# A graph layer with recurrent windows and attention: loads, norms, leaky maximum, mask and exponents moved between engines

**Profiler page.** One profiled execution on the slowest core, in us unless ns is written; L12 is line 12 of the kernel. 1 busy time (PEld: TensorE's weight loads), 2 busy tenths in 40 slices (PEclk: granted clock), 3 DMA queues, 4 the chain that ended last, 5 costly groups with the idle time before them and its releaser, 6 DMA issues.

```text
span 732.4 us, 13939 instructions
## 1 busy us (share of the span) xinstructions
PE 708.4 (97%) x4666; PEld 639.8 (87%) x4666; DVE 669.5 (91%) x1920; ACT 574.6 (78%) x1253; POOL 166.5 (23%) x296
## 2 busy tenths in 40 slices
...
GB/s 268 31 30 1 1 58 92 84 59 116 58 157 84 51 159 70 148 59 105 99 72 131 73 131 58 134 98 59 135 68 166 67 71 104 59 141 120 58 30 57
DMA packets 88950, 65.24 MB, mean 89 GB/s; under 512 B 4784, under 2 KB 82992, under 8 KB 88880
## 3 DMA queue, kind: packets, MB, share of 16 engines
...
## 4 chain that ended last, share of the span: by engine, by line
PE 70%; DVE 14%; ACT 7%; DMA 3%; issue 3%; POOL 2%; SPq 2%; DVEq 0%; POOLq 0%; ACTq 0%
PE ps_a L502 6%; PE ps_b L502 6%; PE ps_b L514 6%; PE ps_b L503 5%; PE ps_a L514 5%; PE ps_a L503 5%; PE ps_b L441 3%; PE ps_a L527 3%; PE ps_a L528 3%; PE ps_a L535 3%; PE ps_b L527 3%; PE ps_b L535 3%; PE ps_b L528 3%; PE ps_a L441 2%; PE ps_b L464 2%
## 5 line engine op out<-in xcount | busy, mean ns | idle before, releaser
L621 ACT ACTIVATE gates_a<-ps_a,bias 128x256 f32<-128x256 f32 (+2 forms) x312 | 156.9, 563 | 51.5 <-PE ps_a L535 44.0
L621 ACT ACTIVATE gates_b<-ps_b,bias 128x256 f32<-128x256 f32 (+2 forms) x312 | 156.5, 563 | 21.3 <-PE ps_b L535 14.4
L502 PE MATMUL ps_a<-h_hi_a,W_hi 128*128 128x256 f32 (+2 forms) x312 | 106.5, 352 | 1.6 <-ACT h_hi_a L611 1.1
L502 PE MATMUL ps_b<-h_hi_b,W_hi 128*128 128x256 f32 (+2 forms) x312 | 106.9, 355 | 0.5 <-DVE h_lo_b L714 0.4
L503 PE MATMUL ps_a<-h_hi_a,W_lo 128*128 128x256 f32 (+2 forms) x312 | 99.8, 329 | 0.0
L503 PE MATMUL ps_b<-h_hi_b,W_lo 128*128 128x256 f32 (+2 forms) x312 | 99.0, 329 | 0.0
L514 PE MATMUL ps_b<-h_lo_b,W_hi 128*128 128x256 f32 (+2 forms) x312 | 73.3, 331 | 0.0
L514 PE MATMUL ps_a<-h_lo_a,W_hi 128*128 128x256 f32 (+2 forms) x312 | 73.1, 330 | 0.0
L502 PEld LDWEIGHTS ps_a<-h_hi_a,W_hi 128*128 128x128 f32 x312 | 58.7, 188 | 10.3 <-ACT h_hi_a L611 1.8
L627 ACT ACTIVATE gates_b<-cell_b 128x512 f32<-128x512 f32 (+2 forms) x88 | 45.7, 520 | 26.4 <-DVE cell_b L746 23.5
L502 PEld LDWEIGHTS ps_b<-h_hi_b,W_hi 128*128 128x128 f32 x312 | 59.1, 189 | 7.9 <-issue 2.2
...
## 6 DMA issues: line engine op xcount, KB each, us to landing
...
```

The lines of the kernel that those rows point to most:

```text
L502: mm(ps, W_hi[:, p - 1, 0, c], x_hi, start=True, stop=False)
L621: nc.scalar.activation(S.gate[scratch(k)][:, gate, 0:w], S.ps[b.bank][:, 0:w], ACT.Tanh, bias=bias[:, c:c + 1], scale=1.0 if gate == G els ...
```

**Timings so far.**

| | us |
|---|---|
| median of three runs | 735.09 (733.91 to 735.53) |
| the profiled execution, its own time | 734.68 |
| its span in the profile | 732.4 |
| TensorE busy in the span | 708.4 (97%) |
| VectorE busy | 669.5 (91%) |
| ScalarE busy | 574.6 (78%) |
| GpSimd busy | 166.5 (23%) |

**Task.**

```python
h = jnp.maximum(_layernorm(x, axis=-1), 0.0)          # x: 128 batches of 128 x 128, fp32
# first layer: two graph convolutions, then LSTMs over windows of 1, 2, 3 and 4 rows
h = relu(einsum('ts,bsh->bth', adj, h @ Wg0 + bg0))
h = relu(einsum('ts,bsh->bth', adj, h @ Wg1 + bg1))
for p in range(1, 5):                                 # each pass works on what the pass before wrote
    nw = T // p
    wins = h[:, :nw * p, :].reshape(B * nw, p, H)
    last = lstm_last(Wih[p-1], Whh[p-1], bih[p-1], bhh[p-1], wins)
    h = h.at[:, arange(nw) * p + (p - 1), :].set(last.reshape(B, nw, H))
x = x + h
# second layer: attention on the graph
h = jnp.maximum(_layernorm(x, axis=-1), 0.0)
Wh = einsum('bnf,fo->bno', h, W)
e = (Wh @ a1)[:, :, None] + (Wh @ a2)[:, None, :]
e = where(e >= 0, e, 0.2 * e)
e = where(adj[None] == 0, -inf, e)
return x + einsum('bij,bjo->bio', softmax(e, axis=-1), Wh)
```

**Patch.** The first load of B is split in three (two batches, two, four); the LSTM weights are requested only after A's x has landed, and the late constants after B's first half. In the first and last round VectorE computes var + eps and the shift, and GpSimd the power alone; in the last round's second norm VectorE also makes two of each four batches, and the Relu moves to the emptying of V. In the spreading rounds ScalarE adds the own score and takes the leaky maximum in one Prelu for each batch (before: two VectorE instructions for each half). The rows for the maxima come back by a plain transfer, and VectorE adds the mask before it reduces. In the last round VectorE subtracts the maximum and ScalarE takes the exponent of a half at once (before: one exponent for each batch, with a bias). Products of ones run on TensorE ahead of the work, two before the first constant and two after. The three order lists are new: the steps are the same but stand in another order.

```diff
+WARM_BEFORE, WARM_AFTER = 2, 2
...
 START = {
-    "B": """n.0 n.1 n.4 bias.0 n.2 n.6 n.3 n.8 bias.1 n.5 n.7 n.9 U.0 H.0 bias.4 bias.2 split.1 U.1 M.0 H.1 split.2
+    "B": """n.0 n.1 n.4 n.6 n.8 bias.3 bias.2 bias.0 n.2 n.3 n.5 n.7 U.0 n.9 H.0 bias.1 bias.4 U.1 M.0 split.1 H.1
...
+        def at_edge(g):
+            return g in (0, ROUNDS - 1)
+        def shares(N, S, g):
+            return g == ROUNDS - 1 and N is S.norm[1]
...
-        def act_norm(act, N, g, piece):
+        def act_norm(act, S, N, g, piece):
...
-                for b in range(h * BB, (h + 1) * BB):
+                for b in range(h * BB, h * BB + 2 if shares(N, S, g) else (h + 1) * BB):
...
-                empty(half(S.hT, k), ACT.Copy)
+                empty(half(S.hT, k), ACT.Relu)
...
-                act.wait_ge(S.top_ready, g * 2 + k + 1)
+            elif kind == "leaky" and spreads(g):
+                act.wait_ge(S.rows_in, (g + 1) * 16)
                 for b in range(k * BB, (k + 1) * BB):
                     c = slice(b * P, (b + 1) * P)
-                    last = nc.scalar.activation(S.prob[:, c], S.prob[:, c], ACT.Exp, bias=S.top[:, b:b + 1])
-                last.then_inc(S.exp_ready, 1)
+                    last = nc.scalar.activation(S.prob[:, c], S.prob[:, c], ACT.Prelu, bias=S.WhX[:, b, S2:S2 + 1],
+                                                alpha=ALPHA)
+                last.then_inc(S.leaky_ready, 1)
+            elif kind == "exp":
+                act.wait_ge(S.lowered, g * 2 + k + 1)
+                nc.scalar.activation(half(S.prob, k), half(S.prob, k), ACT.Exp).then_inc(S.exp_ready, 1)
...
+                if at_edge(g):
+                    c = slice(h * BB, (h + 1) * BB)
+                    dve.wait_ge(N.moments_ready, 2 * g + h + 1)
+                    nc.vector.tensor_scalar(N.var[:, c], N.mv[:, c, 1], EPS, None, ALU.add).then_inc(N.var_ready, 1)
+            elif piece in (8, 9) and at_edge(g):
...
+                nc.vector.scalar_tensor_tensor(N.shift[:, c], N.mv[:, c, 0], -1.0, N.rstd[:, c], ALU.mult, ALU.mult)\
+                    .then_inc(N.shift_ready, 1)
+                if shares(N, S, g):
...
+                    for b in range(h * BB + 2, (h + 1) * BB):
+                        c = slice(b * P, (b + 1) * P)
+                        last = nc.vector.tensor_scalar(N.y[:, c], N.x[:, c], N.rstd[:, b:b + 1], N.shift[:, b:b + 1],
+                                                       ALU.mult, ALU.add)
+                    last.then_inc(S.shared, 1)
...
-                    nc.vector.tensor_tensor(s, s, second, ALU.add).then_inc(S.scored, 1)
...
                     dve.wait_ge(S.others_in, (g + 1) * 16)
+                    nc.vector.tensor_tensor(by_batch(s, BB), by_batch(s, BB), mask[:, :].unsqueeze(1)
+                                            .to_broadcast([P, BB, P]), ALU.add).then_inc(S.others_masked, 1)
+                    dve.wait_ge(S.others_masked, g * 2 + k + 1)
...
+                    dve.wait_ge(S.top_ready, g * 2 + k + 1)
+                    nc.vector.tensor_tensor(by_batch(s, BB), by_batch(s, BB), S.top[:, k * BB:(k + 1) * BB].unsqueeze(2)
+                                            .to_broadcast([P, BB, P]), ALU.add).then_inc(S.lowered, 1)
...
+            if piece in (6, 7) and at_edge(g):
...
+                nc.gpsimd.tensor_tensor(N.rstd[:, c], N.var[:, c], neg_half[:, c], ALU.pow).then_inc(N.rstd_ready, 1)
...
-            for S in (B, A):
-                load_norm(sp, S, 0, 0, BB, S.x_first_in)
-                load_norm(sp, S, 0, BB, GB)
+            load_norm(sp, B, 0, 0, 2, B.x_first_in)
+            load_norm(sp, B, 0, 2, BB, B.x_second_in)
+            load_norm(sp, B, 0, BB, GB)
+            load_norm(sp, A, 0, 0, BB, A.x_first_in)
+            load_norm(sp, A, 0, BB, GB)
+
+            sp.wait_ge(A.x_norm_in, 16)
...
+            act.wait_ge(B.x_second_in, 16)
             act.dma_start(late_sb[:, :], late).then_inc(late_in, 16)
...
+            def warm_up(products):
+                for _ in range(products):
+                    nc.tensor.matmul(by_batch(A.ps[NBANK - 1][:, :], BB), ones[:, :],
+                                     ones[:, :].unsqueeze(1).to_broadcast([P, BB, P]), start=True, stop=True)
+
+            warm_up(WARM_BEFORE)
             pe.wait_ge(early_in, 16)
             nc.tensor.matmul(A.ps[0][:, 0:P], ones[:, :], adjT_sb, start=True, stop=True).then_inc(prep_mm, 1)
...
             pe.wait_ge(diag_ready, 1)
+            warm_up(WARM_AFTER)
             walk(pe, pe_item)
```

More of the change, by code:

```diff
@@ L75 @@
-    "B": """n.0 n.1 n.4 bias.0 n.2 n.6 n.3 n.8 bias.1 n.5 n.7 n.9 U.0 H.0 bias.4 bias.2 split.1 U.1 M.0 H.1 split.2
[L76 to L84, removed]
+    "A": """n.0 n.1 n.4 n.6 n.8 n.2 n.3 n.5 n.7 U.0 n.9 H.0 U.1 M.0 R.0 r.0 H.1 load.0+1 g.0 o.0 M.1 i.0 n.0+1 n.1+1
+        R.1 t.0 r.1 w.0 o.1 n.2+1 g.1 h.0 l.0 i.1 t.1 w.1 h.1 l.1 o.2 n.3+1 g.2 i.2 t.2 w.2 h.2 n.4+1 l.2 n.6+1
+        x.3 g.3 q.3 n.5+1 f.3 i.3 c.3 t.3 o.3 w.3 h.3 l.3 g.4 o.4 x.5 i.4 t.4 w.4 h.4 n.8+1 l.4 n.7+1 g.5 q.5
+        i.5 n.9+1 o.5 f.5 c.5 t.5 w.5 h.5 l.5 x.6 q.6 g.6 f.6 o.6 i.6 c.6 t.6 w.6 h.6 l.6 g.7 i.7 o.7 t.7 w.7
+        h.7 l.7 x.8 g.8 q.8 o.8 i.8 f.8 x.9 c.8 t.8 w.8 h.8 l.8 o.9 g.9 q.9 i.9 f.9 c.9 load.0+2 t.9 w.9 x.10
+        h.9 l.9 g.10 f.10 q.10 i.10 o.10 c.10 t.10 w.10 T.0 T.1 res.0+1""".split(),
@@ new lines @@
+    "B": """n.0 n.1 n.4 n.6 n.8 bias.3 bias.2 bias.0 n.2 n.3 n.5 n.7 U.0 n.9 H.0 bias.1 bias.4 U.1 M.0 split.1 H.1
+        load.0+1 n.0+1 n.1+1 R.0 n.4+1 n.6+1 r.0 M.1 n.2+1 n.3+1 split.2 g.0 R.1 i.0 r.1 split.3 split.4 g.1 t.0
+        i.1 t.1 o.0 w.0 o.1 w.1 h.0 n.8+1 h.1 l.0 l.1 g.2 n.5+1 o.2 i.2 t.2 w.2 x.3 h.2 n.7+1 n.9+1 l.2 g.3 f.3
+        q.3 i.3 o.3 c.3 t.3 U.0+1 w.3 h.3 U.1+1 l.3 g.4 o.4 i.4 H.0+1 t.4 w.4 h.4 x.5 load.0+2 l.4 g.5 o.5 q.5
+        f.5 i.5 c.5 t.5 w.5 h.5 l.5 x.6 g.6 q.6 f.6 i.6 o.6 c.6 t.6 w.6 h.6 l.6 g.7 H.1+1 o.7 i.7 t.7 M.0+1 w.7
+        h.7 l.7 x.8 g.8 q.8 o.8 i.8 f.8 x.9 c.8 t.8 w.8 h.8 l.8 q.9 g.9 o.9 i.9 f.9 c.9 t.9 w.9 x.10 h.9 l.9
+        g.10 f.10 q.10 i.10 R.0+1 o.10 c.10 t.10 r.0+1 w.10 T.0 M.1+1 T.1 g.0+1 R.1+1 o.0+1 r.1+1 m.0 m.1 g.1+1
+        i.0+1 t.0+1 o.1+1 i.1+1 t.1+1 w.0+1 m.4 m.6 w.1+1 m.2 h.0+1 m.8 h.1+1 l.0+1 l.1+1 m.3 g.2+1 m.5 o.2+1
+        m.7 V.0 i.2+1 t.2+1 m.9 w.2+1 h.2+1 x.3+1 l.2+1 g.3+1 f.3+1 q.3+1 i.3+1 o.3+1 W.0 V.1 c.3+1 t.3+1 w.3+1
+        h.3+1 W.1 l.3+1 g.4+1 W.2 o.4+1 res.0+1 i.4+1 x.5+1 turn.0 t.4+1 w.4+1 rows.0""".split(),
@@ L85 @@
 }
 LOOP = {
[L87 to L103, removed]
+    "A": """U.0 m.0-1 m.1-1 m.4-1 U.1 H.0 m.6-1 mask.0-1 m.8-1 M.0 add.0-1 m.2-1 m.3-1 H.1 R.0 m.5-1 r.0 M.1 g.0
+        V.0-1 R.1 r.1 mask.1-1 o.0 m.7-1 g.1 i.0 o.1 t.0 i.1 add.1-1 W.0-1 t.1 w.0 w.1 m.9-1 h.0 h.1 l.0 l.1
+        n.0+1 n.1+1 g.2 i.2 V.1-1 o.2 t.2 n.2+1 w.2 n.4+1 h.2 x.3 n.6+1 l.2 g.3 q.3 f.3 o.3 n.3+1 i.3 n.5+1
+        W.1-1 c.3 W.2-1 turn.0-1 t.3 w.3 h.3 rows.0-1 l.3 g.4 i.4 o.4 t.4 w.4 h.4 l.4 top.0-1 x.5 top.1-1 q.5
+        o.5 g.5 turn.1-1 i.5 f.5 mask.2-1 c.5 t.5 w.5 h.5 l.5 x.6 leaky.0-1 g.6 q.6 f.6 o.6 i.6 c.6 t.6 w.6 h.6
+        l.6 g.7 o.7 i.7 t.7 w.7 x.8 h.7 l.7 tops.0-1 g.8 q.8 o.8 x.9 n.7+1 sub.0-1 f.8 mask.3-1 i.8 c.8 t.8 w.8
+        h.8 l.8 leaky.1-1 q.9 sub.1-1 o.9 g.9 i.9 f.9 c.9 t.9 w.9 x.10 exp.0-1 h.9 l.9 g.10 q.10 f.10 i.10 c.10
+        exp.1-1 o.10 t.10 out.0-1 w.10 n.8+1 out.1-1 out.2-1 n.9+1 load.0+2 T.0 T.1 res.0+1 store.0-1""".split(),
@@ new lines @@
+    "B": """h.4 l.4 n.0+1 n.1+1 g.5 n.4+1 f.5 q.5 add.0-1 mask.2-1 i.5 o.5 c.5 t.5 w.5 x.6 mask.0-1 n.2+1 h.5 l.5
+        g.6 n.3+1 mask.3-1 mask.1-1 q.6 f.6 i.6 o.6 c.6 t.6 w.6 h.6 l.6 top.0-1 g.7 i.7 top.1-1 o.7 t.7 w.7
+        turn.1-1 h.7 l.7 x.8 g.8 q.8 tops.0-1 o.8 f.8 i.8 c.8 t.8 w.8 h.8 x.9 l.8 n.5+1 leaky.0-1 sub.0-1 n.6+1
+        q.9 g.9 exp.0-1 n.8+1 f.9 out.0-1 i.9 leaky.1-1 sub.1-1 c.9 o.9 U.0+1 t.9 w.9 h.9 l.9 exp.1-1 x.10 n.7+1
+        g.10 o.10 f.10 q.10 n.9+1 i.10 H.0+1 c.10 out.1-1 t.10 M.0+1 U.1+1 w.10 H.1+1 R.0+1 r.0+1 out.2-1
+        store.0-1 M.1+1 T.0 T.1 add.1-1 res.0+1 R.1+1 r.1+1 g.0+1 m.0 g.1+1 m.1 i.0+1 i.1+1 t.0+1 m.2 o.0+1
+        o.1+1 m.4 t.1+1 m.6 m.8 w.0+1 w.1+1 h.0+1 h.1+1 l.0+1 l.1+1 m.3 g.2+1 m.5 o.2+1 V.0 m.7 i.2+1 x.3+1
+        t.2+1 w.2+1 m.9 h.2+1 l.2+1 g.3+1 q.3+1 f.3+1 o.3+1 V.1 W.0 i.3+1 c.3+1 t.3+1 load.0+2 W.1 w.3+1 h.3+1
+        W.2 l.3+1 g.4+1 turn.0 rows.0 o.4+1 i.4+1 t.4+1 x.5+1 w.4+1""".split(),
@@ L104 @@
 }
 END = {
[L106 to L120, removed]
-}
@@ L130 @@
-END_TURNS = ("ABBAAABAAABAAABBABABABABAABAABAABBABABBAAAAAAAAAAAABBABAAABABABBABBBBBBABAABAABBABABBABBBAAABAABBAAB"
-             "BABBBABAAABABBAAAABABBAAABABABAABABBAABAAAAABABABAABABAAAAABABABAABBABAABBBBAABAABAABAAABBAAAAABAAAA"
-             "AAABBAAAAAAAAAAAAAAABBBBAABAABBBAAAAAAAAAAAAABAABBABBBABABABBBBBAAAAAABAAABAAABABABBBAABAAAAA")
+    "A": """m.0-1 m.1-1 m.4-1 m.6-1 U.0 add.0-1 m.2-1 U.1 H.0 H.1 M.0 m.8-1 R.0 V.0-1 m.3-1 r.0 m.5-1 M.1 m.7-1 g.0
```

(57 more changed lines are left out.)

68 lines of the change are left out of this document (29 added, 39 removed).

**After the run.** Slower: a run takes 0.8% more time than it did.

| | before | after |
|---|---|---|
| median of the runs, us | 735.09 (733.91 to 737.05, 5 runs) | 741.04 (740.55 to 742.17, 5 runs) |
| ratio to before | | 1.008, 95% interval 1.0068 to 1.0092 |
| the profiled execution, its own time | 734.68 | 742.17 |
| its span | 732.4 | 740.4 |

What follows compares the result with a forecast made beforehand. TensorE was taken to bound the middle, so gains come only from the ends: 735.1 - 4 (start) - 0.7 (warm-up) - 0.8 (end) = 729.6 us, range 726.3 to 733.6.

Steps and rivals of the forecast that it cites:

- The ends: Start and end of the kernel: all the gain must come from there, 5.5 us.
- The loop: Middle, 120 to 400 us: TensorE is the limit, so work taken from VectorE there cannot shorten the time.
- The step that failed: Loop: the mask's move and ScalarE's leaky maximum, about 3.3 us a group, are off the path.
- The step before it: Loop: TensorE, busy 278.39 of 280.00 us, is the limit; relieving VectorE gains nothing.
- strongest case for a slower kernel: Loop: ScalarE's longer work delays bank emptying, TensorE loses 1.1 us in seven rounds, about 737.3 us; slower by over 0.2%: 0.10.
- The start: Start: B's small loads first bring 3.5 to 4.5 us, taken as 4, plus 0.7 in the sum.
- B's first half: Start: first half of B's norm on ScalarE at about 7 us, from 7.74.
- without gaps at 11 us: Start: TensorE runs gapless from about 11 us, from 15.17.
- The warm-up products: Start: may add up to 1 us of gain; the sum has 0.7.
- The end: End of the kernel: net gain of 0.8 us allowed for all its changes.
- Sharing the norm: End: sharing with VectorE halves ScalarE's 1.65 us; with small GpSimd steps leaving the chain, about 1.5 us.
- the wide exponents: End: two calls of 0.64 us replace a 2.43 us run of eight, each needing a VectorE subtraction of about 0.68 us.

**Why the prediction was wrong.**

The forecast was 729.6 us, faster by 5.5; measured were 741.04 us against 735.09, slower by 6.0. The ends brought 2.5 to 3.4 us of the 5.5 forecast for them. The loop, which was taken to be indifferent, cost 11.4 us.

**The step that failed: the mask's move and the leaky maximum "are off the path, since ScalarE is busy 224.59 of those 280 us".** The step before it, that TensorE was the limit in the loop (278.39 of 280 us) and taking work from VectorE would bring nothing, is not contradicted: no run's loop was shorter than the 589.4 us of the kernel before. But a loop in which the limiting engine shows no idle time has little to win when the others' work is moved, and it can lose; whether it loses is not read from their average idle time. The engines work through their lists in order and hand to each other many times in a round; what is put ahead of a handoff delays TensorE even where the receiving engine has idle time elsewhere. The prediction also charged only ScalarE, and never VectorE's additions of the mask, though VectorE was busy in 266.94 of the 280 us.

**The main cause of the slower time is the mask's addition on VectorE.** It is 28 additions of 0.69 us, 19 us of work, in each of six rounds two of them just ahead of the step of stream B that TensorE waits for next; left out, they gave back 7.1 us. VectorE's busy time as a whole did not grow, since ScalarE took over the leaky maximum (669.5 us before, 669.1 after; from 260 to 600 us 326.78 and 317.51). So it is not the amount of VectorE's work that cost; that it is the place of the new work is argued from this, as no run moved the additions alone. With that addition alone left out the kernel took 733.91 us instead of 741.04, and TensorE was busy in 339.94 of 340 us instead of 337.36, although VectorE still waited nearly as long for the rows (5.1 against 5.3 us from 179 to 700 us). The Trainium skill, in "VectorE: DVE Perf Modes" under "The TRN2 errata — SBUF-src ops pay a fixed extra latency per instruction", gives 691 ns for an fp32 addition of 512 elements; the trace agrees with a median of 684 ns. The price could be read before the change, from an addition of the same width in the end's timeline (0.68 us); it was not charged in the loop.

**The wait for the rows was the plausible rival, and taken away it gave little.** The trace showed six waits of VectorE for A's rows, 6.1 us in sum, and six of TensorE of 5.3 us behind them. With the read issued sooner TensorE's wait fell to 0.7 us and the kernel took 740.4 us. The loop's first round grew by 1.8 us, behind a new wait of 2.0 us, but the five rounds behind it, without that, took 439.0 us against 440.2 (431.1 before the change; 434.4 without the mask's addition). With the read cut into two halves it took 739.3 us, from 735.77 to 743.27, which leaves open how large a part of the price the wait is. With the maxima moved behind the convolution TensorE waited 13.4 us elsewhere and the kernel took 758.71.

**ScalarE's leaky maximum costs, though less.** The prediction's strongest case for a slower kernel was that ScalarE's longer work makes TensorE lose 1.1 us a round, and 737.3 us. The loss is of that kind: 11.4 us over seven rounds are 1.6 a round. The amount of its work was charged too high (3.3 us for eight activations; two blocks of four Prelus took 1.26 to 1.28 us each), and the engine was mainly another: with a quarter of the Prelus in place of all of them the kernel took 739.37 us, 1.7 less, where the mask's addition gave 7.1. In the order of before, ScalarE's part was the dearer one: Prelu alone added 22 us (757.02), the mask alone 17 us (751.82). There ScalarE, though only 84% busy, ran two 1.3 us blocks of Prelus and a norm from 188.78 to 192.67 us ahead of gates that TensorE then waited 0.90 us for.

**The new order of the loop was not the culprit.** With the loop's lists of before and the new operations the kernel took 769.13 us, and its loop 38.2 us more than before the change. The new lists won back 27 of these 38 us.

**The start: 4.7 us forecast, 1.8 to 2.7 measured.** (B's first transposes came 1.8 us sooner, A's 2.7.) B's first half began at 6.81 us as forecast (7), from 7.74. The second half did not follow: VectorE stood 1.68 us until 8.45 for the late constants, ahead of the second half's statistics at 9.37, and ScalarE began it at 12.33, from 12.99. TensorE was not without gaps at 11 us: it was busy in 3.81 of the 7.2 us from 8.0 to 15.2. With the constants requested at once the second half began at 10.98 us, but the kernel took 743.92 us: VectorE then stood 3.47 us until 21.67 for the x of B's next group, and TensorE 3.20 us behind it. In the kernel after VectorE waits for that load until 20.82 us, and the forecast had no term for it. The warm-up products, put at 0.7 us, were followed by faster ones at first (eight products of 128 columns took 1.14 us from 8.72, in the kernel before 2.04 from 9.53), but they did not hold the clock, and no run left them out. After the gaps, the last of 2.23 us until 14.12, the granted clock was 0.50 from 15.2 to 18.6 us, that is 1.2 of 2.4 GHz, as these windows of the kernel after show (busy PE, PEld, DVE, ACT, POOL; granted clock, share and rate of DMA):

```profile
8.00:15.20 7.20, 3.81 (x24) 2.98 (x25) 5.48 (x35) 3.93 (x11) 2.02 (x2) 1.00 0.85 299
15.20:18.60 3.40, 3.40 (x18) 3.40 (x17) 2.40 (x10) 1.31 (x3) 1.01 (x1) 0.50 1.19 305
18.60:24.00 5.40, 5.15 (x27) 3.38 (x26) 3.87 (x15) 3.40 (x7) 1.58 (x4) 1.00 0.14 43
```

The clock's column alone does not compare the two starts: in the kernel before it shows 1.00 from 8.0 to 18.6 us, yet two products of 512 columns took 2.08 us there from 15.17 and 1.10 us from 19.51.

The Trainium skill, in "TensorE: Matmul & The Clock Gate" under "What's actually happening", says that the throttled state is the default and that activity releases it; the trace agrees: the first four warm-up products took 3.77 us, the next four 1.88 us, and behind the stretch at half the clock, in which TensorE was busy 3.40 of 3.40 us, it was 1.00 from 18.6 us.

**The end: 0.8 us forecast, 0.7 measured.** Sharing the norm took ScalarE's part from 1.65 to 0.88 us, and the wide exponents took 1.23 us in place of 2.43 behind 1.28 us of subtractions. The total held; no run took its parts apart.

**What stays open:** 3.6 us of the loop's 11.4 remained without the mask's addition. A part of them may be Prelu's; the two were not taken away together.
